# Retention stage of a four-layer block: a new order of work within a step, and the last five groups in a program of their own

## The edit

Within a step, each of VectorE, TensorE and ScalarE gets another order. On VectorE the two updates of the state are taken apart: one stands right behind the second half of the rotation, the other behind the normalisation by head; the first masking of scores stands behind the addition of the MLP; and the addition of the projection moves from the start of the next step to the end of the same one. On TensorE `mlp_up` goes ahead of `states` and `head_variances` ahead of `keys_by_values`; on ScalarE `values_copied` goes ahead of `scales_spread` and `second_raw` ahead of `qk_copied`. The pipeline then runs only to t = 33, and what is left of the last five groups is written out by hand in `last_groups` of each engine: three chains of inverse square roots, the first for two groups' heads (38 columns) and the second for two groups' rows, in place of five. The doublings of the oscillator's tables on ScalarE, and the matmuls that keep TensorE running in the drain, move with it.

```diff
-        LAG = 7
+        TOGETHER = STEPS + 2
 
         def run(step):
 
             def go(eng):
-                for t in range(STEPS + LAG):
+                for t in range(TOGETHER):
                     step(t, t % RING, lambda n: 0 <= t - n < STEPS)
             return go
 
...
                 def step(t, u, on):
-                    tables_doubled(t, u, on)
+                    values_copied(t, u, on)
                     scales_spread(t, u, on)
-                    values_copied(t, u, on)
                     outputs_copied(t, u, on)
                     rows(t, u, on)
                     input_rows(t, u, on)
                     mlp_rows(t, u, on)
                     first_raw(t, u, on)
                     rows_copied(t, u, on)
+                    second_raw(t, u, on)
                     qk_copied(t, u, on)
-                    second_raw(t, u, on)
                     mlp_hidden(t, u, on)
                     queries_by_head(t, u, on)
 
...
+                def last_groups():
+                    last = STEPS - 1
+                    act.wait_ge(s["y_ready"], 2 * STEPS)
+                    act.wait_ge(s["var_ready"], last)
+                    act.activation(sqT[:].rearrange("p a b -> p (a b)"), b_y[:, 0:256], ACT.Square,
+                                   scale=DH ** -0.5)
+                    act.activation(yT[:, last % RING], b_y[:, 0:256], ACT.Copy).then_inc(s["yT_sb"], 1)
+                    tables.doubled(act, 0, 4)
+
+                    act.wait_ge(s["rs_ready"], TOGETHER + 1)
+                    act.wait_ge(s["scale_ready"], last - 2)
+                    spread_out(last - 2, slice(6, 22), head_rs[:])
+                    spread_out(last - 1, slice(22, 38), head_rs2[:])
+                    act.wait_ge(s["nmr_ready"], TOGETHER + 1)
+                    act.wait_ge(s["xzt_ready"], TOGETHER)
+                    last_rows(last - 3, 2).then_inc(s["xz_ready"], 1)
+                    tables.doubled(act, 4, 6)
+                    act.wait_ge(s["xzt_ready"], TOGETHER + 1)
+                    last_rows_copied(2)
+                    act.wait_ge(s["w2_ready"], last - 3)
+                    last_hidden(last - 3, hidden, b_xv)
+                    tables.doubled(act, 6, 9)
+
+                    act.wait_ge(s["rs_ready"], TOGETHER + 2)
+                    act.wait_ge(s["scale_ready"], last)
+                    spread_out(last, slice(6, 22), head_rs[:])
+                    act.wait_ge(s["nmr_ready"], TOGETHER + 2)
+                    last_rows(last - 2, 0)
+                    last_rows(last - 1, 2).then_inc(s["xz_ready"], 1)
+                    act.wait_ge(s["xzt_ready"], TOGETHER + 2)
+                    act.wait_ge(s["w1_ready"], last - 2)
+                    last_rows_copied(0)
+                    tables.doubled(act, 9, 10)
+                    act.wait_ge(s["w2_ready"], last - 2)
+                    last_hidden(last - 2, hidden, b_xv)
+                    last_hidden(last - 1, hidden2, b_y)
+
+                    act.wait_ge(s["nmr_ready"], TOGETHER + 3)
+                    last_rows(last, 2).then_inc(s["xz_ready"], 1)
+                    act.wait_ge(s["xzt_ready"], TOGETHER + 3)
+                    last_rows_copied(2)
+                    act.wait_ge(s["w2_ready"], last - 1)
+                    last_hidden(last, hidden, b_xv)
+
                 run(step)(act)
+                last_groups()
...
                 def head_variances(t, u, on):
                     if on(3):
                         g = t - 3
-                        if not on(1):
+                        if t < 4:
+                            wait(pe, s["kv_taken"], 2 * (t - 1))
+                        else:
                             wait(pe, s["var_taken"], t - 3)
                         wait(pe, s["yT_sb"], g + 1)
+                        variances()
...
@@ -732,16 +789,100 @@
                     rows_turned(t, u, on)
                     project(t, u, on)
                     qk_turned(t, u, on)
+                    mlp_up(t, u, on)
                     states(t, u, on)
-                    mlp_up(t, u, on)
                     queries_keys(t, u, on)
                     values_gate(t, u, on)
+                    head_variances(t, u, on)
                     keys_by_values(t, u, on)
-                    head_variances(t, u, on)
                     both_outputs(t, u, on)
                     both_scores(t, u, on)
...
+                def last_groups():
+                    last = STEPS - 1
+                    pe.wait_ge(s["hT_sb"], last - 3)
+                    pe.wait_ge(s["x_next"], last - 4)
+                    down(last - 4, b_wq, hT)
+                    pe.wait_ge(s["yT_sb"], STEPS)
+                    pe.wait_ge(s["var_taken"], last)
+                    variances()
+                    pe.wait_ge(s["att_raw"], 2 * STEPS)
+                    pe.wait_ge(s["att_masked"], 2 * STEPS)
+                    fill(2)
+
+                    pe.wait_ge(s["rs_spread"], last - 1)
+                    scales(banks[:, 2, :], head_rs)
+                    pe.wait_ge(s["rs_spread"], last)
+                    scales(banks[:, 3, :], head_rs2)
+                    fill(1)
+                    projected(last - 2, banks[:, 4, :], gyT)
+                    last_rows_turned(2, TOGETHER)
+                    pe.wait_ge(s["var_taken"], STEPS)
+                    projected(last - 1, b_og, gyT2)
+                    pe.wait_ge(s["xzT_sb"], TOGETHER + 1)
+                    up(last - 3, b_xv, xzT[:, 2:4])
+                    fill(1)
+                    pe.wait_ge(s["hT_sb"], last - 2)
+                    pe.wait_ge(s["x_next"], last - 3)
+                    down(last - 3, b_wq, hT)
+                    fill(2)
+
+                    pe.wait_ge(s["rs_spread"], STEPS)
+                    pe.wait_ge(s["yn_ready"], last)
+                    scales(banks[:, 2, :], head_rs)
+                    fill(1)
+                    last_rows_turned(0, TOGETHER + 1)
+                    pe.wait_ge(s["yr_ready"], last - 1)
+                    projected(last, banks[:, 4, :], gyT)
+                    pe.wait_ge(s["xzT_sb"], TOGETHER + 2)
+                    up(last - 2, b_xv, xzT[:, 0:2])
+                    up(last - 1, b_y, xzT[:, 2:4])
+                    pe.wait_ge(s["hT_sb"], last - 1)
+                    pe.wait_ge(s["x_next"], last - 2)
+                    down(last - 2, b_wq, hT)
+                    pe.wait_ge(s["hT_sb"], last)
+                    down(last - 1, banks[:, 3, :], cosq)
+                    fill(2)
+
+                    last_rows_turned(2, TOGETHER + 2)
+                    fill(1)
+                    pe.wait_ge(s["xzT_sb"], TOGETHER + 3)
+                    up(last, b_xv, xzT[:, 2:4])
+                    fill(2)
+                    pe.wait_ge(s["hT_sb"], STEPS)
+                    pe.wait_ge(s["x_next"], last - 1)
+                    down(last, b_wq, hT)
+                    fill(2)
+
                 run(step)(pe)
+                last_groups()
...
                 def projection_added(t, u, on):
-                    if on(6):
-                        g = t - 6
+                    if on(5):
+                        g = t - 5
                         x2 = pair(resid, g)
                         wait(dve, s["wo_ready"], g + 1)
                         dve.tensor_tensor(x2, b_og[:, 0:256].rearrange("p (c d) -> p c d", c=2), x2,
...
@@ -1005,30 +1150,121 @@
 
                 def step(t, u, on):
                     row_statistics(t, u, on)
-                    projection_added(t, u, on)
+                    mlp_statistics(t, u, on)
                     variances_taken(t, u, on)
-                    mlp_statistics(t, u, on)
                     aggregated(t, u, on)
                     newton = chain_begun(t, on)
                     block_joined(t, u, on)
                     chain_ended(t, newton)
+                    cos_part(t, u, on)
                     means(t, u, on)
                     values_centred(t, u, on)
-                    cos_part(t, u, on)
                     sin_part(t, u, on)
+                    second_state(t, u, on)
                     first_keys_values(t, u, on)
-                    second_state(t, u, on)
-                    first_state(t, u, on)
                     gated_values(t, u, on)
                     second_keys_values(t, u, on)
-                    first_scores_masked(t, u, on)
                     heads_normalised(t, u, on)
+                    first_state(t, u, on)
                     gated(t, u, on)
                     mlp_joined(t, u, on)
+                    first_scores_masked(t, u, on)
+                    projection_added(t, u, on)
+                    if t == TOGETHER - 1:
+                        last_variances(STEPS - 3, slice(6, 22))
                     second_scores_masked(t, u, on)
...
+                def last_chain(k, lo, width):
+                    t, chain = TOGETHER + k, RS_LINKS + 1
```

(166 more changed lines are left out.)

28 lines of the change are left out of this document (8 added, 20 removed).

## The computation

```python
def _retention(x, Wq, Wk, Wv, Wg, Wo, gn_s, gn_b, Dm, cos, sin):
    Q, K = _rotate(x @ Wq, cos, sin), _rotate(x @ Wk, cos, -sin)     # by head
    V = x @ Wv
    att = jnp.einsum('bnhd,bmhd->bhnm', Q, K) * Dm                   # decay, causal
    Y = jnp.einsum('bhnm,bmhd->bnhd', att, V)
    Y = (Y - Y.mean(-1)) * jax.lax.rsqrt(Y.var(-1) + EPS)            # by head
    Y = Y.reshape(B, S, D) * gn_s + gn_b
    return jax.nn.swish(x @ Wg) * Y @ Wo
for i in range(L):
    Yr = _retention(_layer_norm(X, ln_scale, ln_bias), ...) + X
    X = jax.nn.gelu(_layer_norm(Yr, ln_scale, ln_bias) @ W1[i]) @ W2[i] + Yr
```

## Where the time went without the edit

| | us |
|---|---|
| median of three runs (lowest, highest) | 663.48 (660.34, 666.81) |
| the profiled execution: its own time, its span | 663.22, 661.4 |
| from 230 to 330 us, busy: VectorE | 95.73 |
| the same stretch: TensorE | 81.81 |
| the same stretch: ScalarE | 62.79 |
| the same stretch: GpSimd | 34.41 |
| from 380 to 400 us, busy: VectorE, TensorE, GpSimd | 10.84, 15.58, 0.00 |
| last addition of the retention ends | 400.63 |

### Its profile

The page is one execution under the profiler, slowest core; times in us unless marked ns, Lnnn a source line. Parts: engine busy times, 40 slices in busy tenths (PEclk is TensorE's granted clock), DMA queues, the critical chain, the costliest instruction groups (busy, mean ns, idle before and its releaser), DMA issues. The chain is left out here.

```text
span 661.4 us, 15683 instructions
## 1 busy us (share of the span) xinstructions
PE 535.9 (81%) x5236; PEld 416.6 (63%) x5236; DVE 562.5 (85%) x1816; ACT 348.9 (53%) x799; POOL 214.6 (32%) x225
## 2 busy tenths in 40 slices
PE   1767787878787878787878679979939999997994
PEld 1555666666666666666666555669715577655993
DVE  6799999999999999999999667968896899995563
ACT  2655666666665666665665445938633431021770
POOL 2343333333333333333333300717610000045462
PEclk9877899998999998999999889989969999999898
DMA  9959999990000000000000003123120000001325
GB/s 319 375 103 172 173 167 172 166 143 3 1 2 2 2 1 2 1 2 2 2 1 2 1 0 105 52 64 89 49 64 0 0 2 0 1 24 54 89 66 148
DMA packets 61136, 43.41 MB, mean 66 GB/s; under 512 B 4640, under 2 KB 58272, under 8 KB 60800
## 3 DMA queue, kind: packets, MB, share of 16 engines
q1 hardware_dynamic: 56160, 35.42, 27.5%
q0 software_dynamic: 2496, 5.13, 2.3%
q10 hardware_dynamic: 2400, 1.84, 0.9%
HBM read 18.38 MB, written 24.01 MB: 64 GB/s over the span
## 5 line engine op out<-in xcount | busy, mean ns | idle before, releaser
L501 POOL TENSOR_TENSOR att<-att,small 128x512 f32<-128x512 f32 x64 | 81.6, 1275 | 122.6 <-ACT att L362 122.6
L521 POOL TENSOR_TENSOR qk<-cosq,sinq 128x512 f32<-128x512 f32 x32 | 40.6, 1269 | 115.9 <-DVE sinq L846 115.9
L1185 POOL DMA_INDIRECT rows_back<-ffn_yt,ffn_front x46 | 48.4, 1051 | 39.9 <-DVE ffn_yt L1536 34.4
L370 ACT ACTIVATE xz<-resid,nmr,rs 128x128 f32<-128x128 f32 x128 | 53.6, 504 | 7.0 <-DVE nmr L905 7.0
L1365 PE MATMUL banks<-ffn_xtT,ffn_wt 128*128 128x128 f32 x368 | 51.7, 286 | 2.2 <-DVE ffn_hr L1530 2.1
L815 DVE SCALAR_TENSOR_TENSOR state<-kv_sum,small 128x128 f32<-128x128 f32 x64 | 53.1, 867 | 0.0
L614 PE MATMUL banks<-wo,gyT 128*128 128x128 f32 x128 | 22.3, 298 | 35.4 <-DVE gyT L913 35.4
L659 PE MATMUL banks<-small,xz 128*128 128x128 f32 x128 | 22.6, 292 | 33.9 <-DVE gate L823 16.7
L1365 PEld LDWEIGHTS banks<-ffn_xtT,ffn_wt 128*128 128x128 f32 x368 | 47.4, 201 | 2.7 <-ACT ffn_wt L1212 2.3
L431 ACT ACTIVATE qkT<-banks 128x512 f32<-128x512 f32 x32 | 19.1, 598 | 48.3 <-PE banks L669 48.3
L614 PEld LDWEIGHTS banks<-wo,gyT 128*128 128x128 f32 x128 | 17.3, 196 | 41.2 <-issue 41.2
(11 more groups left out here) (260 smaller groups left out, 1503.0 us busy)
## 6 DMA issues: line engine op xcount, KB each, us to landing
rows_in<-zero_rows SPq DMA_DIRECT2D x16, 1032.0 KB, 20.3
shared_tab<-in_rot SPq DMA_DIRECT2D x3, 1024.0 KB, 12.2
routed_sb<-in_routed SPq DMA_DIRECT2D x1, 3072.0 KB, 12.0
ffn_front<-rows_in SPq DMA_DIRECT2D x46, 64.5 KB, 1.9
ffn_yg<-rows_back SPq DMA_DIRECT2D x8, 256.0 KB, 3.7
shared_tab<-in_rot ACTq DMA_DIRECT2D x1, 1024.0 KB, 10.0
w<-in_W SPq DMA_DIRECT2D x2, 512.0 KB, 7.6
times<-in_times SPq DMA_DIRECT2D x1, 1024.0 KB, 4.9
```

The lines of the kernel that those rows point to most:

```text
L370: ins = act.activation(xz[:, n], resid[:, (g % GROUPS) * 2 + n % 2], ACT.Identity, scale=rs[:, n:n + 1], bias=nmr[:, n:n + 1])
L501: pool.tensor_tensor(att[:, c, HALF:HEADS], att[:, c, HALF:HEADS], spread(causal.unsqueeze(1), 1, HALF), ALU.mult) \
L521: pool.tensor_tensor(qk[:, v].rearrange("p a b c -> p (a b c)"), cosq[:].rearrange("p a b -> p (a b)"), sinq[:].rearrange("p a b -> p (a b ...
L1185: pool.indirect_dma_start(rows_back, bass.IndirectOffsetOnAxis(ap=token, axis=0), yt[:, j % RING], None).then_inc(stored[j % RING], 16)
```

## Timing with the edit

The edit saved 9.3% of the run time.

The kernel after took 603.32 us (median of four runs, 597.73 to 607.67) beside 663.06 us before: a ratio of 0.9067, with a 95% interval from 0.898 to 0.915. The ratio and its interval leave out the slow run of 607.67 us, 1.7% above the fastest.

What follows compares the result with a forecast made beforehand. The prediction took VectorE to set the pace in the regular steps, partly waiting inside instructions while GpSimd works. Sum: 663.5 - 31 (steps) - 8 (drain) = about 624 us, range 604 to 650.

Steps and rivals of the forecast that it cites:

- The mechanism: Regular steps: VectorE sets the pace, but part of its busy time is waiting inside instructions beside GpSimd, 2.17 us a step.
- The step that failed: Regular steps: half of the 2.17 us counted, about 1.0 us in each of some 31 steps, -31 us.
- The two reasons for halving: Regular steps: first masking can fall on the heads' gating; TensorE, under 20% slack, and its loop come up behind.
- The second part of the gain: Regular steps: second masking brought forward beside VectorE's own masking, freeing the 128x6 addition into vv, 1.09 us a step.
- The drain's term: Drain: two chain rounds fewer at 7.5 us each, 15 us, half counted: -8 us.
- The strongest way to a slower kernel: Regular steps: VectorE waits for TensorE's product at the projection's addition, 0.7 us a step, 677 us; slower 0.06.

## Looking back

### Why the prediction was too cautious

**The mechanism was right, and it is the main cause.** The forecast said that VectorE sets the pace, and that part of its busy time is waiting inside instructions while GpSimd works. With GpSimd's three operations of a step cut from 512 to 32 columns and the old order kept on every engine (which leaves out part of the result), the two state updates fell from 1.69 to 0.67 us, the 128x6 addition into vv from 1.05 us on average to 0.17, and the step from 10.91 to 8.72 us. With the new order and GpSimd's full work the step took 8.60 us. So the change puts GpSimd's 3 x 1.27 us beside instructions of VectorE that are not stretched by it, and this carries most of the 60 us: with the new order and the old drain the kernel took 611.96 us, with the old order and the new drain 653.53, beside 664.21 before. Two places were also tried one by one: with the two state updates put back together the step took 10.07 us, with ScalarE's second copy of raw scores put back 8.91. The rest of VectorE's new order was not taken apart.

**The step that failed: counting half of the gain per step.** The forecast worked out 2.17 us a step and put 1.0 us of it into the sum, over 31 steps: -31 us. This term was mis-sized: between the traces a step lost 2.3 us from step 17 on, and the 30 steps from step 4 to step 33 lost 57.6 us together, 1.9 us each. The two reasons for halving did not come true:

- *The first masking was to fall on the gating of the heads.* It did so before, in 4 of the 17 steps from 150 to 340 us, where the gating took 1.3 to 1.5 us; one of them, with the masking of GpSimd, is below. In the other 13 it took 0.55 or 0.56 us. After, it took 0.48 us in 17 of 18, as it comes ahead of that masking. With the two state updates put back together behind the rotation VectorE came to it later, and it took 0.92 us.
- *TensorE was to come up as the next limit.* It came close, but did not set the step: in the kernel after it was busy 141.24 of 144.00 us between 156 and 300 us, but VectorE had no wait listed from 150 to 300 us. With TensorE's old order put back the regular step still took 8.59 us. TensorE's 81.81 busy us of 100 before gave 8.9 us a step, more than fits in 8.6; after, the same work took 8.4 us a step, at a granted clock of 1.00 where it had been 0.96 in the same stretch of the kernel before.

```profile
222.23 1.26 POOL L501 TENSOR_TENSOR att<-att,small 128x512 f32<-128x512 f32 x1 [1.86 <-ACT att L362]
222.31 1.47 DVE L913 SCALAR_TENSOR_TENSOR gyT<-ynT,gn,gate 128x256 f32<-128x256 f32 x1
```

**The second part of the gain came by another road than said.** The forecast wanted GpSimd's second masking beside VectorE's own masking of scores. It runs beside the four bn_stats and the four bn_aggr (the statistics of the normalisation), and ends as the addition into vv begins. Those keep the durations that they had before with GpSimd idle beside them (timeline of the kernel before):

```profile
257.01 0.47 DVE L861 BATCH_NORM_STATS2 stats<-resid 128x6 f32<-128x128 f32 x2
...
258.36 0.38 DVE L869 BATCH_NORM_AGGREGATE mv<-stats 128x2 f32<-128x6 f32 x4
```

Where ScalarE's second copy of raw scores was put back behind its copy of the queries and keys, the masking started later, that addition took 0.65 us in place of 0.17 and the step 8.91 us. The forecast sized this part at 1.09 us, from one step in which the addition took 1.26 us; the mean was 1.05, and 0.86 came back. The gating (0.22) and the first operation of the chain (0.12), of which it counted no gain, made up for that.

**The drain's term came near by luck.** The forecast took two rounds of the chain out, at 7.5 us each, and counted half of the 15 us, as the rounds that are left carry two groups each: -8 us. From the last regular step's nmr to the end of the last addition the traces show 40.4 us before and 30.8 after, so 9.6, and the new drain alone took the kernel from 664.2 to 653.5 us. But only one round left the path. Of the five chains before, no instruction reads the result of the fifth: it ends at 397.25 us, while the last addition waits 2.95 us for TensorE and starts at 400.21. The four others took 34.2 us (nmr at 360.24 to 394.45), 8.6 each, and the three of the kernel after 23.5 us (302.61 to 326.06), 7.8 each: the rounds that are left did not grow longer. From the last of these nmr to the end of the last addition it is 7.4 us in place of 6.2. So a round too many and a halving without need nearly cancelled.

**The strongest way to a slower kernel did not happen.** The forecast priced it at 0.7 us a step: the projection is now added at the end of its own step, where VectorE may have to wait for TensorE's product. VectorE waited 1.0 us in total for it between 35 and 170 us and not at all from 170 to 300 us.

**What kept the gain from being larger** is in the first 17 steps: -18.5 us over 13 of them, 1.4 us each, where the later ones gave 2.3. While the zeroed rows are written out (DMA at 153 to 178 GB/s until about 150 us), TensorE stands still now and then for no reason that the profile names (`issue`). Waits of TensorE in the kernel after, 55 to 150 us (total us, times, longest us):

```profile
PE banks L754 <- issue: 3.5, 1, 3.5
PE banks L765 <- issue: 2.9, 1, 2.9
PE banks L643 <- issue: 1.8, 1, 1.8
```

and VectorE waits for it, 35 to 170 us:

```profile
DVE ynT L1090 <- PE banks L705: 5.8, 7, 2.0
DVE cosq L981 <- PE banks L765: 4.9, 3, 2.3
```

From 150 to 300 us TensorE has no such wait. That the DMA causes these is a reading of the two stretches and was not tried; the kernel before, with DMA at about the same rate, shows 0.2 us of such waiting there, so the DMA alone does not account for them. Behind the pause of 2.9 us, though not behind that of 3.5 us, the granted clock of TensorE was 0.50 (1.2 GHz) from 144 to 146 us in place of 1.00, and the step from 144.47 to 155.87 us took 11.40 us.

### What to carry to other kernels

Busy time of VectorE may be waiting: compare the duration of one instruction where GpSimd is idle with the same one where it runs. Here the whole difference per step was won by an order, 2.28 us of means for a step 2.30 us shorter. Place under GpSimd's operations those of VectorE that read PSUM (the banks that TensorE writes), and bn_stats and bn_aggr, and keep operations with two inputs in SBUF (the memory of the other tiles) and this tensor_scalar for GpSimd's pauses. Before discounting such a gain for other engines, look whether the waits that would stop it are in the trace; here they were not. And before counting the rounds of a drain, look which of them the last result waits for.

### What the runs showed of the hardware

Beside a GpSimd operation that reads and writes SBUF, VectorE's operation with two SBUF inputs (128x128 into state) took 0.88 us on average in place of 0.34, and tensor_scalar from SBUF (128x6) 1.05 in place of 0.17 to 0.19; both end as GpSimd's operation ends or go on from there. The Trainium skill, page "SBUF — State Buffer", section "Who interferes with whom", says that VectorE and GpSimd share a port pair as an exclusive lock, that VectorE takes for an instruction with two SBUF inputs, against a GpSimd instruction that reads SBUF, or for one in a two-port mode, which tensor_scalar can enter; by it the first stretches and the second can, and the traces agree. Which mode the tensor_scalar ran in no run here shows.

Not expected when the forecast was made: bn_stats (two of 128x128 in 0.48 us) and bn_aggr (four in 0.38 us) run beside GpSimd's 1.27 us masking without being stretched (0.47 to 0.49 and 0.38 us with GpSimd idle), though all their operands are in SBUF; the forecast had taken every operation with SBUF operands alone to be stretched. The same section of that page of the Trainium skill says that an instruction of VectorE with at most one SBUF input, outside the two-port modes, does not contend; the rows agree.

GpSimd's own addition of 128x512 took 1.27 us in the steps shown of the kernel before, and 1.31 us in the kernel after, where a state update of VectorE had begun 0.16 us ahead of it.
